# Targets' rows gathered raw and projected to queries inside the feed-forward's steps, in a graph-attention layer

## What was changed

The head handles only sources. The table in DRAM holds raw h_target and x (copied DRAM to DRAM; the first two tiles are gathered from the inputs themselves). A sorted tile's raw target rows are gathered, and in the steps of the feed-forward their statistics are taken (`take_stats`), and they are normalised, transposed, projected to a query and kept transposed; `project_out` adds the bias and, through the identity, the kept rows to the same accumulation in PSUM, in place of an addition on VectorE. Groups of rows whose step lies ahead of the feed-forward get their reciprocal root on VectorE by three Newton steps (`newton`), later ones by GpSimd's power as before. Ten of the 16 adjacency tiles are marked by ScalarE, whose accumulator counts them at once; six by VectorE, counted by ScalarE. The adjacency ring has six slots in place of four; kv rows are stored two tiles at a time by the sync queue; the flag is formed in the first steps. Five steps lead the feed-forward, edge work begins three steps ahead.

```diff
-            for s in range(2):
-                row_stats(0, s)
-                row_moments(0, s)
...
-                find_edges(QT * c)
-                find_edges(QT * c + 1)
...
-            for c in range(CHUNKS):
-                project(c, 0)
-                if c > 0:
-                    make_keys(c - 1)
-                if c + 1 < CHUNKS:
-                    turn_rows(c + 1, 0)
-                project(c, 1)
...
-            def add_target(n):
...
+    COMPARED = [0, 1, 2, 3, 10, 14]
...
     CR = 3
     YR = 2
-    LEAD = 3
+    QR = 6
+    OWN_RING = 8
+    LEAD = 5
+    EDGES_LEAD = 3
+    RAMP = 0.35
+    DIRECT = 2
     PIECE = 5
-    FIRST_ROWS, STEP_ROWS = 15, 6.5
-    RING = 62
...
+        own_work = {step: [] for step in range(-LEAD, TILES + 1)}
+        latest = TILES
+        for m in range(TILES - 1, -1, -1):
+            latest = min(latest, first_use[m] - 2)
+            if len(own_work[latest]) == (1 if latest >= -1 else 2):
+                latest -= 1
+            own_work[latest].insert(0, m)
+
...
+        own_next = max(1, len(own_work[-LEAD]))
+        rows_to_fetch = [(m, -1) for m in range(own_next)]
+        for m in range(TILES):
+            rows_to_fetch += [(m, j) for j in range(SLOTS[ORDER[m]])]
+            for _ in range(2 if m == 0 else 1):
+                if own_next < TILES:
+                    rows_to_fetch.append((own_next, -1))
+                    own_next += 1
+        fetched_by, rows_by = {}, 0.0
...
+            load_x(0)
             for w, a in enumerate((ln1_scale, ln1_bias)):
                 sp.dma_start(ln1_col[:, w, :], a.rearrange("(k p) -> p k", p=P),
                              allow_slow_non_contiguous=True).then_inc(ln_loaded, 16)
-            load_x(1, 0)
-            for s in range(2):
-                load_x(s, 1)
-            for t in range(AR):
+            sp.dma_start(node_i[:, :], nodemask.rearrange("(t p) -> t p", p=P)).then_inc(node_loaded, 16)
+            load_x(1)
+            load_adj(0)
+            load_adj(1)
+            load_adj(2)
+            load_x(2)
+            load_adj(3)
+            load_x(3)
+            for t in range(4, 9):
+                load_adj(t)
+            for t in range(9, 12):
                 load_adj(t)
             sp.dma_start(node_target[:, :, :], nodemask.rearrange("(q u b) -> u q b", q=QUARTERS, b=UB),
-                         allow_slow_non_contiguous=True).then_inc(late_loaded, 16)
+                         allow_slow_non_contiguous=True).then_inc(target_loaded, 16)
+            for dst, a in ((bqo[:, 0:D], bq), (bqo[:, D:KV], bo)):
+                sp.dma_start(dst, a.rearrange("(a n) -> a n", a=1)).then_inc(bias_loaded, 16)
+            for t in range(12, TILES):
+                load_adj(t)
+            for t in range(0, TILES, 2):
+                save_kv(t)
+            sp.dma_start(wq_sb[:, :, :], Wq.rearrange("(k p) n -> p k n", p=P)).then_inc(wq_loaded, 16)
+            for w, a in enumerate((h_target, x)):
+                sp.dma_start(tab_dram[:, w * D:(w + 1) * D], a[:, :]).then_inc(rows_copied, 16)
             for w, a in enumerate((ln2_scale, ln2_bias)):
                 sp.dma_start(ln2_col[:, w, :], a.rearrange("(k p) -> p k", p=P),
...
                 if j < 0:
+                    if m >= OWN_RING:
+                        pool.wait_ge(centred, group_of["own", m - OWN_RING] + 1)
+                    if m < DIRECT:
+                        pool.indirect_dma_start(tab[:, m, 0:D], None, h_target[:, :], at).then_inc(own_gathered[m % OWN_RING], 16)
+                        return
+                    if m == DIRECT:
+                        pool.wait_ge(rows_copied, 32)
                     if m >= TR:
                         pool.wait_ge(y_sum_ready, m - TR + 1)
-                    pool.indirect_dma_start(tab[:, m % TR, :], None, tab_dram[:, :], at).then_inc(gathered[m][piece], 16)
+                    pool.indirect_dma_start(tab[:, m % TR, :], None, tab_dram[:, :], at).then_inc(own_gathered[m % OWN_RING], 16)
                 else:
+                    if (m, j) == (0, 0):
...
+            def turn_own(o):
+                pe.wait_ge(own_normed, o + 1)
+                if o > 0:
+                    pe.wait_ge(query_ready, o)
+                for k in range(DK):
+                    mm = pe.transpose(own_ps[:, k * P:(k + 1) * P], tab[:, o % TR, k * P:(k + 1) * P], ident[:, :])
+                mm.then_inc(own_turned, 1)
+
+            def project_query(o):
+                if o == 0:
+                    pe.wait_ge(bias_ready, 2)
+                    pe.wait_ge(node_ready, 5)
+                pe.wait_ge(own_copied, DK * (o + 1))
+                pe.matmul(own_ps[:, D:KV], ones_bf[:, :], bias_rows[:, 0:D], start=True, stop=False)
+                for k in range(DK):
+                    mm = pe.matmul(own_ps[:, D:KV], own_t[:, o % OWN_RING, k, :], wq_sb[:, k, :], start=False, stop=(k == DK - 1))
+                mm.then_inc(query_projected, 1)
+
...
+                pe.matmul(attn_ps[:, 0:D], ones_bf[:, :], bias_rows[:, D:KV], start=True, stop=False, skip_group_check=True)
+                for k in range(DK):
+                    pe.matmul(attn_ps[:, k * P:(k + 1) * P], own_t[:, own_of(n) % OWN_RING, k, :], ident[:, :], start=False,
+                              stop=False, skip_group_check=True)
                 pe.wait_ge(ctxt_copied, n + 1)
...
+            turn_rows(0)
+
+            pe.wait_ge(node_ready, 1)
+            pe.transpose(banks[7][:, 0:TILES], node_rows[:, :], ident[0:TILES, 0:TILES]).then_inc(node_turned, 1)
+            project(0, range(2))
+            turn_rows(1)
+            project(0, range(2, CT))
+            project(1, range(2))
+            pe.wait_ge(node_ready, 2)
+            make_keys(0)
+            turn_rows(2)
+            project(1, range(2, CT))
+            project(2, range(2))
+            turn_rows(3)
+            make_keys(1)
+            project(2, range(2, CT))
+            project(3, range(2))
+            make_keys(2)
+            project(3, range(2, CT))
+            project_mean()
+            make_keys(3)
 
             classes_flat = in_class[:, :, :].rearrange("p k c -> p (k c)")
             pe.wait_ge(classed, 1)
...
+            def find_edges(t):
+                act.wait_ge(adj_loaded[t % AR], 16 * (t // AR + 1))
+                edges_free(act, t)
+                if t == ER - QT:
+                    act.wait_ge(const_ready, 2)
+                act.activation(edges[:, t % ER, :], adj_sb[t % AR], ACT.Relu, bias=1.0, scale=-STEEP,
+                               accum_out=tally[:, 0, t:t + 1]).then_inc(edges_ready, 1)
+
...
+            def normalise_own(o):
+                act.wait_ge(shift_late_ready, group_of["own", o] + 1)
+                at = column_of["own", o]
+                rows = tab[:, o % TR, 0:D]
+                act.activation(rows, rows, ACT.Identity, bias=shift_late[:, at:at + 1],
+                               scale=rstd_late[:, at:at + 1]).then_inc(own_normed, 1)
+
...
+            def copy_query(o):
+                act.wait_ge(query_projected, o + 1)
+                if QR <= o < TILES:
+                    act.wait_ge(shifted, o - QR + 1)
+                elif TILES + QR <= o < 2 * TILES:
+                    act.wait_ge(query_saved, 16 * (o - QR - TILES + 1))
+                act.copy(query[:, o % QR, :], own_ps[:, D:KV]).then_inc(query_ready, 1)
...
+            unit_stats(0)
+            dve.wait_ge(node_loaded, 16)
+            dve.tensor_scalar(node_rows[:, :], node_i[:, :], 1.0, None, ALU.is_equal).then_inc(node_ready, 1)
+            unit_stats(1)
+            compare(0)
+            dve.wait_ge(node_turned, 1)
+            dve.tensor_copy(node[:, :], banks[7][:, 0:TILES]).then_inc(node_ready, 1)
+            compare(1)
+            dve.wait_ge(node_ready, 2)
+            dve.wait_ge(bkv_loaded, 32)
+            add_bias(0, range(2))
+            compare(2)
+            unit_stats(2)
+            add_bias(0, range(2, CT))
+            compare(3)
+            unit_stats(3)
+            add_bias(1, range(2))
+            pick_all(0)
+            add_bias(1, range(2, CT))
+            split_keys(0)
+            list_edges(0)
+            add_bias(2, range(2))
+            pick_all(1)
+            add_bias(2, range(2, CT))
+            split_keys(1)
+            list_edges(1)
+            compare(10)
+            add_bias(3, range(2))
+            pick_all(2)
+            add_bias(3, range(2, CT))
+            compare(14)
+            split_keys(2)
+            list_edges(2)
+            dve.wait_ge(const_ready, 6)
+            dve.tensor_copy(ext[:, :, 0], target_number[:, :]).then_inc(node_ready, 1)
+            dve.wait_ge(target_loaded, 16)
+            dve.tensor_scalar(ext[:, :, 1], node_target[:, :, :].rearrange("p q b -> p (q b)"), 1.0, None,
+                              ALU.is_equal).then_inc(node_ready, 1)
...
+            def newton(a, b):
+
+                nonlocal newton_steps
```

(159 more changed lines are left out.)

801 lines of the change are left out of this document (377 added, 424 removed).

## The program it belongs to

```python
hs = layer_norm(h_source, ln1_scale, ln1_bias); ht = layer_norm(h_target, ln1_scale, ln1_bias)
q = (ht @ Wq + bq).reshape(T, H, HD) / jnp.sqrt(jnp.float32(HD))     # H = 8, HD = 32
k = (hs @ Wk + bk).reshape(S, H, HD)
v = (hs @ Wv + bv).reshape(S, H, HD)
logits = jnp.where(edge_mask[None] != 0, jnp.einsum('thd,shd->hts', q, k), NEG)
ctx = jnp.einsum('hts,shd->thd', softmax(logits), v).reshape(T, D)
ht = layer_norm(ht + ctx @ Wo + bo, ln2_scale, ln2_bias)
out = _layernorm(x + ht + gelu(ht @ W1) @ W2)                        # W1: 256 x 1024
```

## The kernel as it stood

| | before |
|---|---|
| time, median of 3 | 369.64 us (367.5 to 370.0) |
| the profiled execution | 370.57 us, span 368.7 us |
| busy in the span | TensorE 252.2 us, VectorE 233.1, GpSimd 191.2, ScalarE 157.9 |
| DMA moved | 64.34 MB |

### Its profile

How to read it: one execution, slowest core, us unless ns; L and a number is a source line. 1 busy time by engine, 2 the same in 40 slices (tenths; PEclk the granted TensorE clock), 3 DMA queues, 4 the chain that set the end, 5 groups by cost and what they waited for, 6 DMA issues and landing times. The chain is left out here.

```text
span 368.7 us, 4184 instructions
## 1 busy us (share of the span) xinstructions
PE 252.2 (68%) x1270; PEld 184.1 (50%) x1270; DVE 233.1 (63%) x648; ACT 157.9 (43%) x263; POOL 191.2 (52%) x209
## 2 busy tenths in 40 slices
PE   0349949997997020322999996887987979679910
PEld 0315414434432010211988885777876977568800
DVE  2613168989279873687589795687678769922110
ACT  0816403697575950001557662644634444223200
POOL 2699704325030027778887888888788712301210
PEclk9999977996999555555799998998999899969965
DMA  7993397998993007776665555555654610000010
GB/s 179 385 383 130 140 342 316 333 411 315 405 340 114 1 9 244 216 213 173 201 196 177 163 152 154 159 161 173 190 165 140 157 44 16 15 0 16 14 36 1
DMA packets 27971, 64.34 MB, mean 175 GB/s; under 512 B 6499, under 2 KB 14949, under 8 KB 25894
## 3 DMA queue, kind: packets, MB, share of 16 engines
q0 software_dynamic: 8368, 29.11, 27.0%
q1 hardware_dynamic: 11792, 25.44, 18.7%
q10 hardware_dynamic: 7782, 9.45, 7.2%
HBM read 53.50 MB, written 12.58 MB: 179 GB/s over the span
## 5 line engine op out<-in xcount | busy, mean ns | idle before, releaser
L610 POOL DMA_INDIRECT arena<-kv_scratch,places x79 | 90.7, 1148 | 22.7 <-issue 22.4
L797 PE MATMUL score<-h_t,w_sb 128*128 128x128 f32 x512 | 72.5, 302 | 7.4 <-ACT h_t L1073 7.4
L709 PE MATMUL bank<-arena 128*128 128x512 f32 x128 | 66.7, 661 | 10.8 <-POOLq L553 5.5
L797 PEld LDWEIGHTS score<-h_t,w_sb 128*128 128x128 f32 x512 | 68.3, 215 | 10.8 <-ACT h_t L1073 10.8
L806 PE MATMUL bank<-w_sb,gelu_t 128*128 128x256 f32 x256 | 58.3, 381 | 0.0
L806 PEld LDWEIGHTS bank<-w_sb,gelu_t 128*128 128x128 f32 x256 | 47.7, 190 | 7.7 <-ACT gelu_t L1049 1.7
L709 PEld LDWEIGHTS bank<-arena 128*128 128x128 f32 x128 | 26.5, 212 | 41.5 <-issue 40.2
L1359 DVE TENSOR_TENSOR arena<-arena,tab 128x1024 f32<-128x1024 f32 (+3 forms) x22 | 24.5, 1112 | 16.4 <-DMA arena<-kv_scratch,places 16.4
L606 POOL DMA_INDIRECT tab<-tab_scratch,places x16 | 17.1, 1071 | 33.4 <-DVE place_value L1335 29.0
L627 POOL DMA_INDIRECT out_dram<-y_out,places x16 | 18.2, 1140 | 28.9 <-ACT y_out L1065 26.5
L991 ACT ACTIVATE gelu_t<-arena 128x2048 bf16<-128x2048 bf16 x16 | 30.6, 1910 | 3.6 <-issue 2.1
(11 more groups left out here) (127 smaller groups left out, 382.1 us busy)
## 6 DMA issues: line engine op xcount, KB each, us to landing
arena<-in_adj_dram SPq DMA_DIRECT2D x16, 1024.0 KB, 11.5
kv_scratch<-arena ACTq DMA_DIRECT2D x16, 256.0 KB, 5.5
tab_scratch<-arena ACTq DMA_DIRECT2D x16, 256.0 KB, 4.3
arena<-in_x_dram SPq DMA_DIRECT2D x4, 512.0 KB, 7.4
arena<-in_L_gnn_h_target_dram SPq DMA_DIRECT2D x4, 512.0 KB, 9.0
tab_scratch<-in_x_dram SPq DMA_DIRECT2D x1, 2048.0 KB, 13.8
w_sb<-in_L_gnn_W_dram SPq DMA_DIRECT2D x2, 1024.0 KB, 14.7
arena<-kv_scratch,places POOLq DMA_INDIRECT x79, 3.9
```

The costliest lines, as they stand in the source:

```text
L610: pool.indirect_dma_start(kv_ring[:, ring_at[m] + j, :], None, kv_dram[:, :], at).then_inc(gathered[m][piece], 16)
L709: mm = pe.matmul(proj_ps[n % 2], h_t[:, s, c % 2, k, i * P:(i + 1) * P], weights[:, k, :], start=(k == 0 and s == 0), stop=(k == DK - 1))
L797: mm = pe.matmul(hid_ps[2 * (n % 2) + half][:, f % 4 * P:(f % 4 + 1) * P], w1_sb[:, k, f * P:(f + 1) * P], h2_t[:, n % 2, k, :], start=(k ...
```

## On the chip

The kernel now needs 9.6% less time.

The kernel after takes 332.9 us, the one before 368.61 us (medians of ten runs each): a ratio of 0.904, 95% interval 0.9005 to 0.9076. The profiled executions have spans of 333.3 and 368.7 us, 35.4 us apart.

The account below looks back on a forecast made before the run. The prediction took the head, a chain shared by VectorE and TensorE, to hold back all gathers until places is written. It summed 369.6 - 35 - 8 + 12 = 339 us, leaned to 331 us, range 313 to 346 us.

Parts of the forecast that it names:

- The head, forecast 35 us: Stretch until the table of places is written, at 135.06 us before; places estimated at about 100 us, 35 us sooner.
- VectorE's saved work: In the head, VectorE loses 16 row statistics (6.6 us) and 10 edge comparisons (12.8 us), 19 us in all.
- waits that go too: In the head, unnamed waits counted as vanishing with the removed work, within the estimate of places 35 us sooner.
- The ten marks on ScalarE: In the head, VectorE loses 10 of 16 edge comparisons, 10 x 1.278 = 12.8 us; ScalarE gains them.
- The ramp, forecast 8 us shorter: From places to feed-forward, 38.6 us: fewer gathers precede the first step, though queries need more work first; 8 us off.
- The steps, forecast 12 us longer: Feed-forward: about 2 us more TensorE work in each of some eleven steps, half hidden, 11 us; last steps 1 to 3.
- The lean from 339 to 331 us: Whole kernel: GpSimd's gather stream starts 35 us sooner at nearly the same length, fewer steps remain behind it; hence 331 us.

## Looking back

### Why the prediction came true in its sum, and not in its parts

**The main cause.** The time fell from 368.6 to 332.9 us because the table of places, from which every gather starts, is written at 88.5 us in place of 135.1 us. Behind the table the kernel after is slower than the one before, by 11.2 us. Three parts of the change were priced by runs. Leaving only the targets' work out of the old head moved the table 16.6 us and the kernel to 353.0 us; in that run the marks of the adjacency also began 9 us sooner. Giving ScalarE's ten marks back to VectorE in the new kernel cost 12.0 us of the table and 12.4 us of the kernel (345.25 us). Putting the first four marks back behind GpSimd's constants, the small tables it writes early in the head, cost 12.2 us of the table and 13.4 us of the kernel (346.3 us; 11.6 us by the ratio to the kernel before), with no work added. The three come to 40.8 of the 46.6 us, but that is no exact division: they were taken out of different kernels, and the first and the third overlap, as both move the start of the marks. What the larger adjacency ring, the stores of two tiles at a time and the later loads gave was not separated.

**The head, forecast 35 us, was 46.6 us.** The prediction added VectorE's saved work, 19 us by the rows, to "waits that go too", some 16 us for which it named no wait. The direction was right and the term too small by 11.6 us. The ten marks on ScalarE came true (12.8 us forecast, 12.0 us measured); the order of work, worth as much by the run with late marks, isn't in the sum. The trace of before held the sign: VectorE was busy only 11.86 of the first 45 us, and 10.39 us of its idle time were one wait: the copy of the target numbers, needed only at the head's end, stood ahead of the first mark and waited for GpSimd. With that wait alone moved, the table came 10.8 us sooner and the old kernel took 361.63 us in place of 368.8 us. The prediction read the stretch from 80 to 120 us, where VectorE is busy 31.17 and TensorE 34.98 of 40 us, and not the idle one ahead of it.

**The ramp, forecast 8 us shorter, was 4.1 us longer.** From the table to the first feed-forward matmul it took 42.6 us, after 38.6 us before. The prediction counted on fewer gathers ahead of the first step. GpSimd issued 27 in the ramp before and 28 in the ramp after, so there were no fewer, and a query now passes through the queues of GpSimd, VectorE, ScalarE and TensorE before the first key can be weighed. The first row's chain in the kernel after, from the gather to the first product:

```profile
89.44 1.25 POOL L731 DMA_INDIRECT tab<-in_L_gnn_h_target_dram,places  x1 [15.01 <-DVE place_value L1564]
...
92.60 0.43 DVE L1693 BATCH_NORM_STATS2 stats_own<-tab 128x6 f32<-128x256 f32 x1 [3.00 <-DMA tab<-in_L_gnn_h_target_dram,places]
...
95.61 0.60 ACT L1248 ACTIVATE tab<-tab,shift_late,rstd_late 128x256 f32<-128x256 f32 x1 [28.87 <-DVE shift_late L1737]
...
98.16 1.92 PE L943 MATMUL score<-wq_sb,own_t 128*128 128x256 f32 x4
...
100.59 0.69 DVE L1595 TENSOR_TENSOR arena<-arena,query 128x512 f32<-128x512 f32 x1 [1.05 <-ACT query L1272]
```

It takes 11.1 us from the first gather to the first product. In the kernel before it took 6.7 us, from the gather at 136.00 us, and the product waited only for gathered rows:

```profile
142.74 0.69 DVE L1359 TENSOR_TENSOR arena<-arena,tab 128x512 f32<-128x512 f32 x1 [5.86 <-DMA arena<-kv_scratch,places]
```

These 4.4 us are the whole of the longer ramp: from the first product to the first feed-forward matmul it took 30.9 us before and 30.5 us after. With the roots of this stretch taken on GpSimd in place of the Newton steps on VectorE the kernel took 337.29 us, 4.4 us more, of which the trace shows 1.7 us in the ramp.

**The steps, forecast 12 us longer, were 7.1 us longer, and about half of that for the reason given.** The prediction priced the projection, transpose and identity addition on TensorE at 2 us a step, half hidden. The rows came true (1.03 us and 0.61 us), but far more than half was hidden: with the projection's matmuls and the identity addition left out TensorE was busy 21.8 us less, the steps took 198.5 us in place of 202.2 us, and the kernel 328.93 us, 4.0 us less (5.7 us by the ratio to the kernel before). TensorE looks full, but most of the work added to it fills time in which the step waits for something else.

From 131 to 262 us the kernel after shows TensorE busy 122.6 us of 131 us and weight loads 112.4 us:

```profile
131.00:262.00 131.00, 122.59 (x826) 112.38 (x826) 102.17 (x237) 81.22 (x154) 100.53 (x90) 0.99 0.52 148
```

The Trainium skill, Perfetto Trace Analysis, "Identifying the Most-Contended Engine", says that matmul busy time is no good measure of how close TensorE is to its limit, and advises to look at the busy share of weight loads with the arithmetic done. This case agrees on the first point by the 4.0 us that 21.8 us of less work gave; the weight loads, at 86% of the stretch, would have read as nearly full just the same, so only the run settled it.

**The lean from 339 to 331 us had a wrong reason.** It said that GpSimd's stream of gathers would begin 35 us sooner, keep its length and leave fewer steps behind. The stream ran from 136.00 to 293.53 us before, 157.5 us, and from 89.44 to 259.05 us after, 169.6 us; behind its last gather came 75.2 us before and 74.3 us after. GpSimd was busy about as long in both streams (127.0 and 126.3 us); the 12 us more are two waits, one near the end of the ramp and one in the first step. GpSimd's waits from 88 to 150 us in the kernel after, the first of them still ahead of the stream:

```profile
POOL tab L731 <- DVE place_value L1564: 15.0, 1, 15.0
POOL rstd_late L773 <- DVE var_late L1707: 12.2, 2, 7.2
```

The root of a step stands in the middle of that step's gathers, so when VectorE is late with a variance, gathers behind it wait too. The longer of the two, 7.2 us, is read from the trace: VectorE had itself waited 8.2 us for an exponential, which stood in ScalarE's queue behind the first tile's two activations and a copy from TensorE:

```profile
136.36 0.60 ACT L1241 ACTIVATE gelu_t<-score 128x512 f32<-128x512 f32 x1 [0.71 <-PE score L980]
139.34 0.37 ACT L1223 COPY ctx_t<-bank 128x256 f32<-128x256 f32 x1 [2.38 <-PE bank L925]
139.73 1.28 ACT L1235 ACT_TABLE_LOAD   x1
141.02 0.34 ACT L1235 ACTIVATE logits<-logits 128x24 f32<-128x24 f32 x2
...
141.27 0.18 DVE L1619 TENSOR_REDUCE total<-logits 128x8 f32<-128x24 f32 x1 [8.21 <-ACT logits L1235]
```

No run took these waits alone away, so their price is not shown. But the time behind the table rose and fell with them. Between the first and the last gather GpSimd waited 12.2 us for variances in the kernel after, 10.4 us with all marks on VectorE, 9.9 us with late marks and 7.5 us with TensorE's added work thinned; from the table to the end it took 244.8, 242.8, 242.6 and 238.7 us. In the kernel before it was 0.3 us of waits and 233.6 us. That the steps in the middle run at GpSimd's pace is likely by its queue (from 150 to 262 us it shows issue gaps and waits of half a microsecond or less), but was not tested either.

Forecast parts of -35, -8 and +12 us with a lean of -8 us gave 331 us; measured parts of -46.6, +4.1 and +7.1 us gave 332.9 us by the runs. That the sum came so close is luck: the head gained 11.6 us more than forecast and the ramp 12.1 us less, the steps cost 4.9 us less, and the lean's 8 us were not there. What was right is the main mechanism, that the table comes sooner without this work in the head and the end follows it.

### What to carry to other kernels

Before pricing work that leaves a stage, look at the stage's first idle time and ask which single wait stands there: here one wait, ahead of work that didn't need it, was worth 10.8 us of a head of 135 us and 7 us of the kernel. Where an engine has little idle time left (VectorE, busy 38.55 of 43 us late in the new head), its busy time can turn into the end at full price (ten marks of 1.2 us: 12.0 us), so the next move to try is handing its work to an engine with gaps. An engine that shows 94% busy can still be mostly a filler: take some of its work out and see, before building on it. And when work moves into a pipeline, time its first pass from start to end: here the 4.4 us that the first query's chain added were the whole of what the ramp lost.

### What the runs showed of the hardware

ScalarE marks a tile of 128 x 2048 integers and sums the marks in 1.91 us and an accumulator read of 0.20 us, where VectorE's comparison mostly took 1.22 us (four of six; the other two 1.58 and 2.07 us) and ScalarE's count of the result another 1.92 us and 0.20 us. So moving a mark to ScalarE took 1.2 us off VectorE and added next to nothing to ScalarE:

```profile
L1178 ACT ACTIVATE query<-arena 128x2048 bf16<-128x2048 bf16 x6 | 11.5, 1915 | 2.2 <-DVE arena L1425 2.1
...
L1170 ACT ACTIVATE arena<-arena 128x2048 bf16<-128x2048 int32 x4 | 7.6, 1908 | 0.0
...
L1178 ACT ACTIVATION_READ_ACCUMULATOR query<-arena 128x1 f32 x6 | 1.2, 202 | 0.0
L1170 ACT ACTIVATION_READ_ACCUMULATOR arena<-arena 128x1 f32 x4 | 0.8, 199 | 0.0
```

(ScalarE's groups in the kernel after, first 90 us; L1178 is the count, L1170 the mark.)

TensorE's granted clock was 0.58 of full speed from 88 to 131 us in the kernel after, behind a stretch in which it waited 10.7 us for VectorE's table of classes; the first three query projections took 1.92 us each there, at the low level (1.2 GHz), and those in the steps 1.03 us at the high one (2.4 GHz). The ramp's first chain ran through the slow form of it. The kernel before had a granted clock of 0.50 from 135 to 173 us, so the low clock in the ramp is not new.
